# The causal mask of an attention: added by a bf16 matmul instead of inside the row maximum

### Which function is being tuned?

```python
def _L0_attn_ref(x, wq, w_kv_down, w_k_up, w_v_up, wo):      # 16 heads of 64, S = 512, 4 batches
    q = jnp.einsum('bsd,qd->bsq', x, wq).reshape(B, S, H, D).transpose(0, 2, 1, 3)
    kv_latent = jnp.einsum('bsd,ld->bsl', x, w_kv_down)
    k = jnp.einsum('bsl,ql->bsq', kv_latent, w_k_up).reshape(B, S, H, D).transpose(0, 2, 1, 3)
    v = jnp.einsum('bsl,ql->bsq', kv_latent, w_v_up).reshape(B, S, H, D).transpose(0, 2, 1, 3)
    q = q * cos + _rotate_half(q) * sin
    k = k * cos + _rotate_half(k) * sin
    scores = jnp.einsum('bhsd,bhtd->bhst', q, k) / jnp.sqrt(jnp.float32(D))
    scores = scores + causal[None, None]
    probs = jax.nn.softmax(scores.astype(jnp.float32), axis=-1).astype(q.dtype)
    out = jnp.einsum('bhst,bhtd->bhsd', probs, v)
    return jnp.einsum('bsq,dq->bsd', out.transpose(0, 2, 1, 3).reshape(B, S, H * D), wo)

x = _layernorm(x + _L0_attn_ref(x, ...), axis=-1)
x = _layernorm(x + _L0_ffn_ref(x, ...), axis=-1)
x = _layernorm(x + _L1_attn_ref(x, ...), axis=-1)
x = _layernorm(x + _L1_ffn_ref(x, ...), axis=-1)
```

### Which lines change?

The mask becomes a 128x128 bf16 tile, 0 or -1e30, for the diagonal block alone. A product of the bf16 identity with it opens the accumulation in the 128 columns of the diagonal block, for both heads of a block, and the float32 score product then adds to the bank. The row maximum becomes a plain `tensor_reduce` with `negate`, which writes nothing back to PSUM; before, the operation wrote the masked, negated scores over the scores, and the exponential took them with `scale=-1.0`.

```diff
--- before.py
+++ after.py
@@ -131,7 +131,7 @@
         self.woT = sb("woT", [P, NP0, P])
         self.cos = sb("cos", [P, TPB, HD0])
         self.sin = sb("sin", [P, TPB, HD0])
-        self.cmask = sb("cmask", [P, S])
+        self.cmask = sb("cmask", [P, P], BF16)
         self.lat = sb("lat", [P, NT, LAT])
         self.qk_c = sb("qk_c", [P, 2, TPB, P])
         self.qk_s = sb("qk_s", [P, 2, TPB, P])
@@ -570,7 +570,7 @@
             if u == 0:
                 wait_past(act, recip, n - 1)
             nc.scalar.activation(prob[:, u % 4, 0:width(p)], score_ps(n, p, j)[:, 0:width(p)], ACT.Exp,
-                                 bias=negmax[:, u:u + 1], scale=-1.0,
+                                 bias=negmax[:, u:u + 1],
                                  accum_out=den[:, n % 2, 2 * i + j:2 * i + j + 1]).then_inc(exp_done, 1)
 
         def copy_pT(n, p):
@@ -701,9 +701,8 @@
         def rowmax(n, p, j):
             u = 2 * p + j
             dve.wait_ge(s_mm, NU * n + u + 1)
-            s = score_ps(n, p, j)[:, 0:width(p)]
-            nc.vector.tensor_tensor_reduce(s, s, cmask[:, S - width(p):S], -1.0, 3e38, ALU.add, ALU.min,
-                                           accum_out=negmax[:, u:u + 1]).then_inc(max_done, 1)
+            nc.vector.tensor_reduce(negmax[:, u:u + 1], score_ps(n, p, j)[:, 0:width(p)], AX.X, ALU.max,
+                                    negate=True).then_inc(max_done, 1)
 
         def copy_pT(n, p):
             dve.wait_ge(pT_mm, NU * n + 2 * p + 1)
@@ -1034,9 +1033,12 @@
             if p == 0:
                 pe.wait_ge(qkT_ev, 2 * n + 2)
             for j in range(2):
+                nc.tensor.matmul(score_ps(n, p, j)[:, i * P:(i + 1) * P], identb[:, :], cmask[:, :],
+                                 start=True, stop=False, skip_group_check=True)
+            for j in range(2):
                 r = slice(64 * j, 64 * j + 64)
                 nc.tensor.matmul(score_ps(n, p, j)[:, 0:width(p)], qkT[r, n % 2, 0, i * P:(i + 1) * P],
-                                 qkT[r, n % 2, 1, 0:width(p)], start=True, stop=True
+                                 qkT[r, n % 2, 1, 0:width(p)], start=False, stop=True, skip_group_check=True
                                  ).then_inc(s_mm, 1)
 
         def turn_p(n, p):
@@ -3077,8 +3079,7 @@
     pad[:, :, D] = PADID + np.arange(2 * NE * P).reshape(2 * NE, P)
     c["pad"] = pad.view(f32).reshape(2 * NE, P * ROW)
     c["zeros"] = np.zeros((1, P, D), f32)
-    c["cmask"] = np.concatenate([np.zeros((P, S - P)), np.where(np.arange(P)[None, :] > np.arange(P)[:, None], -1e30, 0)], 1
-                                ).astype(f32)
+    c["cmask"] = np.where(np.arange(P)[None, :] > np.arange(P)[:, None], -1e30, 0).astype(bf16)
 
     cos, sin = rotary(S, HD0)
     first = np.where(np.arange(HD0) < HD0 // 2, -1, 1).astype(f32)
```

### Where does the old version spend its time?

One profiled execution on the slowest core, in us unless ns is written; L12 is line 12 of the kernel. 1 busy time (PEld: TensorE's weight loads), 2 busy tenths in 40 slices (PEclk: granted clock), 3 DMA queues, 4 the chain that ended last, 5 costly groups with the idle time before them and its releaser, 6 DMA issues. The chain is left out here.

```text
span 1534.2 us, 29236 instructions
## 1 busy us (share of the span) xinstructions
PE 1323.8 (86%) x9773; PEld 894.5 (58%) x9773; DVE 956.2 (62%) x2463; ACT 870.2 (57%) x2300; POOL 612.0 (40%) x580
## 2 busy tenths in 40 slices
PE   7999999999985788894299999888999988999986
PEld 5777777777763778883143333325666655666654
DVE  2777777767762422223678888736777755777754
ACT  2655655655642534452067777636877746777851
POOL 1222336326324463343400000127777525777732
PEclk9999999999987999996579999869999999999998
DMA  9960001001002676664000000000000000000001
GB/s 315 323 192 2 1 1 30 1 5 26 2 1 62 185 193 170 167 176 141 0 1 1 1 1 1 1 0 1 1 1 1 2 0 1 2 1 1 2 1 28
DMA packets 52420, 78.34 MB, mean 51 GB/s; under 512 B 18854, under 2 KB 34468, under 8 KB 51412
## 3 DMA queue, kind: packets, MB, share of 16 engines
q1 hardware_dynamic: 47700, 67.03, 15.3%
q0 software_dynamic: 4576, 9.45, 1.7%
HBM read 65.96 MB, written 32.79 MB: 64 GB/s over the span
## 5 line engine op out<-in xcount | busy, mean ns | idle before, releaser
L572 ACT ACTIVATE a_prob<-ps,a_negmax 128x512 f32<-128x512 f32 (+3 forms) x256 | 133.8, 525 | 167.5 <-DVE a_negmax L705 167.5
L446 POOL TENSOR_TENSOR a_qk_r<-a_qk_c,a_qk_s 128x512 f32<-128x512 f32 x64 | 81.5, 1273 | 291.5 <-DVE a_qk_s L695 291.4
L1609 ACT ACTIVATE c_sb_pT<-ps 128x512 f32<-128x512 f32 x256 | 137.4, 601 | 76.7 <-PE ps L1822 75.8
L1679 DVE TENSOR_REDUCE c_sb_negmax<-ps 128x1 f32<-128x512 f32 x240 | 152.7, 684 | 42.0 <-PE ps L1807 41.9
L2206 ACT ACTIVATE l_sb_prob<-ps,l_sb_negmax,l_sb_rn 128x192 f32<-128x192 f32 (+1 forms) x256 | 124.0, 499 | 46.9 <-DVE l_sb_negmax L2308 46.8
L608 ACT ACTIVATE m_hid<-ps,m_w 128x128 f32<-128x128 f32 x316 | 89.9, 368 | 104.7 <-PE ps L1184 103.0
L705 DVE CUSTOM_DVE_ANT_0 ps<-ps,a_cmask 128x512 f32<-128x512 f32 (+3 forms) x256 | 120.3, 512 | 17.5 <-PE ps L1038 17.5
L1038 PE MATMUL ps<-a_qkT 64*128 64x256 f32 (+3 forms) x512 | 107.5, 497 | 18.9 <-ACT a_prob L572 17.8
L2117 POOL TENSOR_TENSOR c_sb_pT<-c_sb_pT,l_sb_tab_s 128x512 f32<-128x512 f32 x64 | 110.3, 1745 | 21.9 <-ACT c_sb_pT L2164 19.1
L497 POOL DMA_INDIRECT m_y_d<-m_yo,m_xr x79 | 76.0, 962 | 101.5 <-DVE m_yo L889 96.1
L710 DVE COPY a_probT<-ps 128x512 f32<-128x512 f32 (+3 forms) x128 | 61.7, 482 | 72.1 <-PE ps L1048 71.7
(11 more groups left out here) (284 smaller groups left out, 3230.8 us busy)
## 6 DMA issues: line engine op xcount, KB each, us to landing
m_w<-w1T SPq DMA_DIRECT2D x79, 258.0 KB
m_rows_d<-pad SPq DMA_DIRECT2D x17, 1040.0 KB, 37.1
m_xr<-m_rows_d SPq DMA_DIRECT2D x79, 65.0 KB, 2.5
m_w<-w2T SPq DMA_DIRECT2D x1, 4096.0 KB, 14.0
m_y<-m_y_d SPq DMA_DIRECT2D x4, 1024.0 KB, 8.8
pre_wqkv<-wqkv SPq DMA_DIRECT2D x6, 256.0 KB
m_y_d<-m_yo,m_xr POOLq DMA_INDIRECT x79, 3.8
keep_x<-x SPq DMA_DIRECT2D x1, 1024.0 KB, 8.8
```

What stands on the lines that cost most here:

```text
L572: nc.scalar.activation(prob[:, u % 4, 0:width(p)], score_ps(n, p, j)[:, 0:width(p)], ACT.Exp, bias=negmax[:, u:u + 1], scale=-1.0, accum_o ...
L1609: nc.scalar.activation(pT[:, m % 2, g + i, t, :], ps[:, pair(exp_turn(e)).start + i, :], ACT.Exp, scale=SCALE).then_inc(exp_done, 1)
L1679: nc.vector.tensor_reduce(negmax[:, m % 2, t, g + i:g + i + 1], ps[:, pair(max_turn(k)).start + i, :], AX.X, ALU.max, negate=True).then_in ...
```

### How fast was the old version?

| | before |
|---|---|
| median of three runs (lowest, highest) | 1538.51 us (1536.01, 1540.06) |
| profiled execution: its own time, its span | 1536.01 us, 1534.2 us |
| busy over the span: PE, PEld, DVE, ACT, POOL | 86%, 58%, 62%, 57%, 40% |
| from 60 to 160 us, busy of 100 us: PE, DVE, ACT, POOL | 95.73, 72.26, 58.99, 29.71 us |
| masked minimum L705, by shape, 60 to 420 us: 512, 384, 256, 128 keys | 713, 578, 444, 310 ns |
| its accumulator read, each | 142 ns |
| exponential L572: busy, idle before it | 133.8 us, 167.5 us (released by L705) |
| scores L1038: busy, idle before it | 107.5 us, 18.9 us (17.8 released by L572) |

### What was predicted before the run?

TensorE, nearly always busy in the first attention, was taken as the bound; 32 head pairs times 0.3 to 0.5 us gave 10 to 16 us more, less 0.5 us: 1538.5 + 12.5 = 1551.0 us, range 1537 to 1565 us.

### Did it help?

New time over old: 1.0057, so slower.

The kernel takes 1546.85 us after the change (median of 20 runs) against 1538.88 us before (20 runs): a ratio of 1.0057 with a 95% interval of 1.0039 to 1.0077, so about 8 us slower.

What follows compares the result with a forecast made beforehand.

Steps and rivals of the forecast that it cites:

- The direction: Whole kernel: the change was forecast to make it slower, chance 0.70, against 0.13 for same and 0.17 for faster.
- the bound: First layer's causal attention: TensorE all but continuously at work, 95.7 of 100 us in an early stretch.
- 0.45 to 0.6 us a head pair for the products: First attention, TensorE: mask products cost 0.6 to 0.8 us a head pair, 0.45 to 0.6 after one falls into a gap.
- 0.1 to 0.2 us back for the maximum: First attention, VectorE: plain maximum takes about 0.1 us off the chain, for two or so of eight per head pair.
- The difference: Net cost per head pair, products less maximum: put at 0.3 to 0.5 us, times 32 head pairs.
- The price of a pair of products: TensorE, before each score pair: two 128-column bf16 mask products estimated at 0.15 to 0.2 us a pair.
- the 0.42 us of a wider pair in the local attention: Later local attention: same trick with 384 columns, 1200.78 to 1201.20, the basis for pricing a pair.
- the strongest way to the other side: TensorE: products hide behind score products' weight loads, only the shorter maximum counts, 32 times 0.2 us, 1532 us; faster 0.17.
- One of four pairs of products: In a head pair, one of four should fall into TensorE's 0.50 us gap ahead of the value product.
- The smaller load of the mask: Start of the run: the mask's load shrinks from 256 KB to 32 KB, which may give 0.5 us.

### Why the kernel became slower, and where the prediction was right and wrong

**The main cause: TensorE was at work nearly all the time in the first attention, and the mask products add work to it.** The products alone, with VectorE's masked minimum kept, made the kernel 1.006 times as long (1.0038 to 1.0083), about 10 us, and the whole change 1.0057 times (1.0039 to 1.0077), about 8 us. The plain maximum alone, without products, gave 0.999 times (0.997 to 1.0009). In the profiles, from the second head pair to the last, the products alone add 9.7 us, the whole change adds 6.6 us and the plain maximum alone takes off 1.4 us.

**The direction and the bound were right, and two of the sizes were not.** The prediction had TensorE as the bound and work moved to it from an engine that mostly waits. VectorE's busy time fell from 956.2 to 945.8 us for the whole kernel, and ScalarE waited for it as long as before (169.9 us against 167.5 us). The forecast of 1551.0 us was 4 us too high. That it came so near is in part luck: it had 0.45 to 0.6 us a head pair for the products, where the products alone added 9.7 us over 30 head pairs, 0.32 us each, and 0.1 to 0.2 us back for the maximum, where the plain maximum alone gave 1.4 us, 0.05 us each. The two misses pull the sum opposite ways. The difference was also rounded from 0.25 to 0.3 us at its lower end.

**The price of a pair of products was judged at 0.15 to 0.2 us from the 0.42 us of a wider pair in the local attention. Gross it is 0.21 us, net 0.12 us.** The missing step was to ask what stood in the same place before. The score product's float32 weight load takes 182 to 186 ns and that of the bf16 product 95 to 98 ns; the scores came 0.98 us after the projection before, the products come 0.89 us after it now, and the scores 0.21 us behind them. That the difference of the loads is what shows in these 0.09 us is inferred from the sizes, and no run isolated it. Thus the strongest way to the other side, products hidden behind the weight loads, held for not quite half of their time.

The added products come every 0.06 us: with each made twice, two more took 0.11 us. The Trainium skill, page "TensorE: Matmul & The Clock Gate", section "Back-to-back issue gap", gives about 56 ns as the gap of an isolated 128-column matmul and about 81 ns sustained with weight loads. The 0.11 us for two agrees with the first and not with the second, though each of these products has its weight load.

**One of four pairs of products was to fall into a wait. In a plain head pair two do, and where routing fills TensorE's idle time none does.** With the products of blocks 1 and 2 alone, a plain head pair took 13.02 us, the same as with no products and the plain maximum. Both fall into the same wait, the one ahead of the value product of block 0: it was 0.50 us before, 0.43 us with the plain maximum alone, and 0.20 us with the two pairs of products besides. The delay of block 1's scores (0.12 us) is carried on and that of block 2's comes on top, 0.23 us in all, up to this wait. Its end does not move with them, because what ends it comes by way of VectorE: VectorE is still busy with the rotation of the next head pair, which comes ahead of block 1's maximum in its order. That maximum starts 1.38 us behind its scores before (124.53 - 123.15) and 1.26 us after (125.22 - 123.96), and 4.28 us behind the widest scores in both (124.53 - 120.25, 125.22 - 120.94). In one head pair with routing work, the four pairs cost 0.45 us together, with nothing absorbed. The prediction took one plain head pair as the pattern of all 32. Of the 30 between the second and the last, 13 took its 13.09 us before, and only 10 of these took 13.24 us after; in the other three TensorE also has work for the routing and almost no idle time (0.06 us), and they took 13.40 us.

```profile
124.53 0.56 DVE L705 CUSTOM_DVE_ANT_0 ps<-ps,a_cmask 128x384 f32<-128x384 f32 x1
```

```profile
125.22 1.01 DVE L704 TENSOR_REDUCE a_negmax<-ps 128x1 f32<-128x384 f32 x2
```

The first of these lines is of the timeline before, the second of that after.

**The plain maximum was to give 0.1 to 0.2 us a head pair. It gives 0.07 us in a plain one, 0.14 us in a few where TensorE waits 0.77 us for an exponential, and nothing where TensorE has no idle time.** From the start of the first 512-wide maximum to the exponential it is 0.73 us after (122.83 - 122.10), where it was 0.79 us: 0.06 us, not 0.1 us. I had compared the whole wait of before with the bare duration of another reduction, and left out the step from one engine to the next. That most of it becomes idle time elsewhere was right.

**The smaller load of the mask, 0.5 us, can't be told.** The first scores started 1.0 us earlier in the profile after, but with the same loads as before and the plain maximum alone they started 3.2 us earlier, in an execution whose matmuls reached their later speed at 17.8 us, where before and after the change they reached it at 31.4 and 31.6 us. So single executions differ by more than this step.

**What is left.** The products alone and the plain maximum alone add up to 9.7 - 1.4 = 8.3 us from the second head pair on, and the whole change takes 6.6 us. Of the 1.7 us between them, one head pair accounts for 1.6 us: it took 17.85 us in the profile after, where it took 18.89 us before and 19.40 us with the products alone. Its counterparts in the next two batches took 0.6 and 0.7 us more, not less. The granted clock tells why. TensorE waits 2.6 us in this head pair before the change and 2.4 us after, and about the end of the wait the clock fell to 0.50, the lower of its two levels (1.2 GHz), for 6.8 us before and for 3.4 us after, in the next two batches for 6.8 us in both kernels. The other 3.4 us at the full clock (2.4 GHz) are worth 1.7 us of TensorE's time, an estimate from the two levels. So the shorter time is the clock's and not the change's; with 1.6 us for it the whole change takes 8.2 us, as the parts do. Windows of before, then of after; the last three columns are the granted clock, DMA share and GB/s:

```profile
205.48:208.89 3.41, 3.09 (x12) 1.68 (x13) 2.71 (x11) 1.85 (x8) 1.40 (x2) 0.50 0.00 0
208.89:212.31 3.42, 3.42 (x18) 3.42 (x18) 0.90 (x3) 1.57 (x4) 0.91 (x1) 0.50 0.00 0
```

```profile
209.06:212.47 3.41, 3.41 (x17) 3.41 (x18) 1.68 (x6) 2.00 (x6) 2.01 (x2) 0.50 0.00 0
212.47:215.89 3.42, 3.42 (x38) 2.80 (x38) 2.36 (x6) 1.20 (x5) 1.16 (x1) 1.00 0.00 0
```

With the products of blocks 1 and 2 alone the same kind of wait left the full clock as it was in one head pair, which took 3.2 us less than its counterparts. A difference of 1 to 3 us between two single profiles is therefore not a price before the clock of each head pair has been compared.

### What carries over to other kernels?

Before moving an elementwise step into a matmul, look which engine has no idle time in that stage: an engine that waits for its inputs gives little back when it is relieved (0.05 us a head pair here). Price the new matmul by what changes between its neighbours, not by its own distance to the next, since a new operation ahead of a slow weight load takes over part of time that was spent anyway. Compare the granted clock, stretch by stretch, before a small difference between two profiles is put down to the change. And count the kinds of iteration: a gap that absorbs work in the plain ones may already be filled in the others.

### What did the runs show of the hardware?

- Mask products whose weight loads take 95 to 98 ns each came every 0.06 us when added: four stand 0.32 us ahead of the scores, and two 0.21 us. The loads hid behind one another.
- The plain `tensor_reduce` from PSUM with 512 columns takes 683 ns and the masked minimum 713 ns; with 384 columns it is 548 against 578 ns. A second operand from SBUF and the result written back to PSUM cost only 30 ns, and the accumulator read of 142 ns overlaps the next operation, so that the exponential starts only 0.06 us sooner without both.
- Scores that accumulate onto the mask (0.85 us from the start of the 384-wide ones to the next operation) take no longer than those that overwrite (0.85 us).
- One and the same group of score products at the beginning of the run took 1.13 us in one execution and 2.08 us in two others. The records of the granted clock begin at 17.8 us in the first and at 31.4 and 31.6 us in the others, and the matmuls get twice as fast at that point, so the clock of 1.00 that is printed ahead of it was not measured.
- Three head pairs of each profile are alike in that TensorE waits 2.3 to 2.6 us in them. About the end of this wait the granted clock fell to 0.50 for 6.8 us in 14 of the 18 of the six profiles, for 3.4 us in two and not at all in two. The 14 took 18.7 to 19.7 us, the two 17.85 and 18.20 us, and the last two 16.12 and 16.56 us.
